# Register loads for two slots at a time in the expert stage of a language-model tower

### What does this kernel compute?

```python
flat = hidden_states.reshape(B * S, H)
probs = softmax(flat @ router_w.T)
topk_probs, topk_idx = top_k(probs, 2)            # 2 of 8 experts
running = 1 + (1 - 0.9) * (probs.sum(axis=0) - 1) + 0.01
balanced = topk_probs / running[topk_idx]
balanced = balanced / balanced.sum(axis=-1, keepdims=True)
h = silu(einsum('th,eih->tei', flat, w1))         # 512 hidden
outs = einsum('tei,ehi->teh', h, w2)
sel = take_along_axis(outs, topk_idx[:, :, None], axis=1)
combined = (sel * balanced[..., None]).sum(axis=1)
h = h_before + combined
```

### What does the change do?

The helper loads a given number of table entries from a given slot on, two at each of its new calls. SyncE and GpSimd call it ahead of each pair of slots. VectorE calls it ahead of w1_now for the numbers of the next pair, and in the loop once more in a group's first pair, ahead of w2_now, since the register numbers that the pass before loaded belong to another pass. The table of landing counts held two values for each slot, of which one was read; it now holds one.

```diff
-        earlier_tab = sb("earlier_tab", [1, SLOTS, 2], I32)
+        earlier_tab = sb("earlier_tab", [1, SLOTS], I32)
...
-        def numbers(eng, kind, table, g, count, low, high):
-
-            if isinstance(g, int):
-                count = min(count, table.shape[1] // (SLOTS // VB) * (SLOTS // VB - g))
+        def numbers(kind, table, g, n, count, low, high):
+
             return nc.values_load_multi_w_load_instructions(
-                table[0:1, bass.ds(table.shape[1] // (SLOTS // VB) * g, count)], engines=(kind,), min_val=low, max_val=high)[1]
+                table[0:1, bass.ds(VB * g + n, count)], engines=(kind,), min_val=low, max_val=high)[1]
...
             def load_group(g):
-                first = numbers(sp, mybir.EngineType.SP, first_tab, g, VB, 0, E * R + (SPARE - 1) * P)
-                for n in range(VB):
-                    load_rows(g, n, first[n])
+                for n in range(0, VB, 2):
+                    first = numbers(mybir.EngineType.SP, first_tab, g, n, 2, 0, E * R + (SPARE - 1) * P)
+                    load_rows(g, n, first[0])
+                    load_rows(g, n + 1, first[1])
...
             def add_group(g):
-                counts = numbers(pool, mybir.EngineType.Pool, earlier_tab.rearrange("p s n -> p (s n)"), g, 2 * VB, 16,
-                                 8 * SLOTS)
-                for n in range(VB):
-                    add_results(g, n, counts[2 * n + (n + 1) % 2])
+                for n in range(0, VB, 2):
+                    counts = numbers(mybir.EngineType.Pool, earlier_tab, g, n, 2, 16, 8 * SLOTS)
+                    add_results(g, n, counts[0])
+                    add_results(g, n + 1, counts[1])
...
                 total(g, n)
                 total(g, n + 1)
+                if n == 0 and not (isinstance(g, int) and g == 0):
+                    e[:] = numbers(mybir.EngineType.DVE, expert_tab, g, 0, 2, 0, E - 1)
                 second_weights(g, n, e[n])
                 inverse(g, n)
                 inverse(g, n + 1)
                 second_weights(g, n + 1, e[n + 1])
                 share_of(g, n, e[n])
                 share_of(g, n + 1, e[n + 1])
-                if n + 3 < len(e):
+                if not isinstance(g, int) or VB * g + n + 3 < SLOTS:
+                    e += numbers(mybir.EngineType.DVE, expert_tab, g, n + 2, 2, 0, E - 1)
                     shifted_by(lambda g, k: first_weights(g, k, e[n + 2]), g, n, -2)
                     shifted_by(lambda g, k: first_weights(g, k, e[n + 3]), g, n + 1, -2)
...
             def expert_group(g):
-                e = numbers(dve, mybir.EngineType.DVE, expert_tab, g, VB + 2, 0, E - 1)
+                e = []
                 if isinstance(g, int) and g == 0:
+                    e = list(numbers(mybir.EngineType.DVE, expert_tab, 0, 0, 2, 0, E - 1))
                     first_weights(0, 0, e[0])
                     first_weights(0, 1, e[1])
                     earlier_counts()
...
-                odd = earlier_tab[:, :, 1:2].rearrange("p s n -> p (s n)")
-                dve.tensor_scalar(odd, half_f[:], 16.0, None, ALU.mult).then_inc(earlier_ready, 1)
+                dve.tensor_scalar(earlier_tab[:, 0:SLOTS:2], half_f[:, 0:SLOTS:2], 16.0, None, ALU.mult).then_inc(earlier_ready, 1)
...
-                even = earlier_tab[:, :, 0:1].rearrange("p s n -> p (s n)")
-                dve.tensor_scalar(even, earlier_f, 16.0, None, ALU.mult).then_inc(earlier_ready, 1)
+                dve.tensor_scalar(earlier_tab[:, 1:SLOTS:2], earlier_f[:, 1:SLOTS:2], 16.0, None, ALU.mult).then_inc(earlier_ready, 1)
```

### What did one profiled run look like?

One profiled execution on the slowest core, in us unless ns is written; L12 is line 12 of the kernel. 1 busy time (PEld: TensorE's weight loads), 2 busy tenths in 40 slices (PEclk: granted clock), 3 DMA queues, 4 the chain that ended last, 5 costly groups with the idle time before them and its releaser, 6 DMA issues.

```text
span 1748.1 us, 51562 instructions
## 1 busy us (share of the span) xinstructions
PE 1625.0 (93%) x17554; PEld 1439.7 (82%) x17554; DVE 1316.3 (75%) x4649; ACT 1125.2 (64%) x4626; POOL 1064.6 (61%) x1313
## 2 busy tenths in 40 slices
PE   3899999999999999999999999999749999999997
PEld 2688888888888888888888888888649888988986
DVE  1688888888888888888888888888655655555553
ACT  1687888888888888888888888888522222222221
POOL 2356676666666666667666666666425655655655
PEclk9999999999999999999999999999969999999999
DMA  7000000000000010000000000000023434434443
GB/s 266 8 11 20 25 25 21 25 23 23 22 26 23 20 27 23 20 25 25 20 26 23 22 22 26 23 20 25 22 64 58 69 59 64 65 60 61 63 62 40
DMA packets 63817, 67.91 MB, mean 39 GB/s; under 512 B 9857, under 2 KB 59522, under 8 KB 63362
## 3 DMA queue, kind: packets, MB, share of 16 engines
q0 software_dynamic: 28800, 32.85, 11.5%
q1 hardware_dynamic: 34242, 32.05, 6.1%
q10 hardware_dynamic: 576, 0.41, 0.1%
HBM read 30.02 MB, written 35.27 MB: 37 GB/s over the span
## 4 chain that ended last, share of the span: by engine, by line
POOL 29%; PE 24%; issue 19%; DMA 12%; DVE 10%; DVEq 3%; ACT 1%; POOLq 1%; SPq 1%; ACTq 0%
DMA regions<-xs,slot 8%; PE ps L901 6%; POOL h_ring L508 5%; PE ps L881 5%; POOL xs L540 4%; POOL regions L550 4%; POOL xg L483 3%; PE ps L888 3%; DVEq L399 3%; DMA out<-prob,dest 2%; POOL sd L504 2%; POOL sd L511 2%; POOL kb_lo L523 2%; POOL h_ring L495 2%; POOL x L490 2%
## 5 line engine op out<-in xcount | busy, mean ns | idle before, releaser
L943 ACT ACTIVATE prob<-ps,nmax 128x128 f32<-128x128 f32 x1536 | 542.9, 386 | 37.5 <-DVE nmax L1144 36.8
L943 ACT ACTIVATION_READ_ACCUMULATOR prob<-ps,nmax 128x1 f32 x1536 | 347.1, 226 | 0.0
L675 PE MATMUL ps<-id_sb,prob 128*128 128x128 f32 x1536 | 239.6, 281 | 28.9 <-DVE y L1172 14.0
L1071 ACT ACTIVATE prob<-ps 128x512 f32<-128x512 f32 x102 | 60.8, 596 | 299.5 <-PE ps L888 299.5
L605 POOL DMA_INDIRECT out<-prob,dest x136 | 219.3, 1613 | 43.8 <-issue 22.6
L1144 DVE TENSOR_REDUCE nmax<-ps 128x4 f32<-128x512 f32 (+1 forms) x256 | 235.9, 947 | 13.0 <-PE ps L662 13.0
L675 PEld LDWEIGHTS ps<-id_sb,prob 128*128 128x128 f32 x1536 | 175.8, 143 | 69.5 <-issue 26.4
L1155 DVE TENSOR_TENSOR prob<-prob,rsum 128x1024 f32<-128x1024 f32 x128 | 171.1, 1337 | 2.2
L603 POOL TENSOR_TENSOR ptick_sb<-half_sb 128x1 f32<-128x1 f32 x136 | 64.8, 476 | 156.3 <-DVE prob L1504 85.1
L934 ACT ACTIVATE prob2T<-ps 128x512 f32<-128x512 f32 x192 | 115.2, 601 | 59.6 <-PE ps L675 59.6
L881 PE MATMUL ps<-prob,w_now 128*128 128x128 f32 x1088 | 135.9, 279 | 18.6 <-DVE w_now L1488 18.6
(11 more groups left out here) (235 smaller groups left out, 4898.9 us busy)
## 6 DMA issues: line engine op xcount, KB each, us to landing
xr<-regions SPq DMA_DIRECT2D x136, 100.5 KB, 2.0
m_sb<-in_m SPq DMA_DIRECT2D x2, 3072.0 KB, 15.5
out<-h_ring SPq DMA_DIRECT2D x64, 96.0 KB, 1.7
out<-prob,dest POOLq DMA_INDIRECT x136, 3.5
regions<-xs,slot POOLq DMA_INDIRECT x128, 2.6
w_sb<-in_w SPq DMA_DIRECT2D x2, 576.0 KB
xg<-in_emb,idx_sb POOLq DMA_INDIRECT x64, 3.4
regions<-zero_rows SPq DMA_DIRECT2D x1, 804.0 KB, 5.1
```

The source lines that it names most:

```text
L675: mm = pe_.transpose(dst[:, n * P:(n + 1) * P], src[:, 4 * part + n, :], id_sb[:])
L943: e = act.activation(dst[:, h, :], bank[:, n * P:(n + 1) * P], ACT.Exp, bias=nm[:, h:h + 1], accum_out=ls[:, h:h + 1])
```

### How fast was the old version?

| | |
|---|---|
| median of 3 runs | 1763.27 us (1762.0 to 1764.53) |
| profiled execution | 1749.88 us, span 1748.1 us |
| mean granted TensorE clock | 0.986 |
| expert stage in the span | from about 1293 us to 1748 us |
| TensorE busy, 1611 to 1714 us | 98.25 us of 103 |
| VectorE busy, 1611 to 1714 us | 58.94 us of 103 |
| GpSimd busy, 1611 to 1714 us | 60.70 us of 103 |

### What happened to the run time?

The edit saved 1.4% of the run time.

| | before | after |
|---|---|---|
| median of the timed runs | 1761.16 us (6 runs, 1758.98 to 1764.53) | 1735.66 us (6 runs, 1728.9 to 1740.43) |
| ratio, with 95% interval | | 0.9855 (0.9832 to 0.9877) |
| profiled execution | 1749.88 us, span 1748.1 us | 1728.9 us, span 1726.7 us |
| TensorE busy, 1611 to 1714 us | 98.25 of 103 us | 103.00 of 103 us |
| expert stage, from TensorE's first up multiplication to the end | 448.8 us | 424.5 us |

What follows compares the result with a forecast made beforehand. TensorE was taken to set the expert stage's pace, waiting on VectorE at group starts. From 1763.3 us, 16 us came off (15 us at boundaries, about 1 us at the stage's start), giving 1747 us, range 1741 to 1756.

Steps and rivals of the forecast that it cites:

- TensorE sets the pace and waits at the groups' starts for VectorE's register loads: Expert stage: pairs start every 6.07 us, 7.41 us at group starts, awaiting w1_now's copy behind VectorE's 4.16 us idle.
- The loads in the ordinary pairs cost nothing: Four loads per group between share and w1_now: copy starts about 1.2 us later, ends before TensorE's start; no cost.
- What a load of two costs, and so what is left at a boundary: VectorE at group starts: 1.7 us per load, about 3.3 us for two; copy 0.8 to 1.1 us earlier.
- How many boundaries, and how much each costs: Group starts in the expert stage: 16 boundaries, each costing 1.34 us before the change, 21 us in all.
- The start of the stage: First row transfer waits for two of SyncE's registers instead of eight, gaining about 1 us.
- GpSimd's loads: GpSimd's 1.07 us load for each pair falls into its wait for earlier additions to land; zero effect.
- The slower case that was named: VectorE's work plus load exceeds 6.07 us per pair: 0.5 us for 68 pairs, 1782 us; slower by over 0.2%: 0.06.

### Why the prediction had the direction and the place right and the size too small

**The main cause.** Before, VectorE loaded ten registers in one block at each start of a group of eight slots, 4.16 us in which it did nothing else, and TensorE waited for the copy of the next pair's weights into w1_now behind it. Its step, from one pair's first up multiplication to the next pair's, was 7.41 us there and 6.17 us behind it in place of two of 6.07 us, 1.45 us at each of the 15 starts of the loop's groups, 21.8 us in all. After, no group's start in the loop costs TensorE that time, and its waits for that copy fell from 18.6 us to 0.3 us. With VectorE's loads changed alone the kernel took 1741.12 us against 1762.27 us, 21 us less, of the 25.5 us of the whole change; with everything but VectorE's loads changed it took 1755.79 us, 2 to 8 us less, and had 18.9 us of those waits.

**TensorE sets the pace and waits at the groups' starts for VectorE's register loads: right.** With the block cut to 1.39 us by leaving out the bounds check, and groups of eight kept, TensorE's steps were 6.07 us at all but one of the groups' starts and the time was 1740.2 us. In the kernel before itself the last group, which loads eight entries, has a block of 3.08 us and a step of 6.06 us. What counts is how much register work stands in one piece ahead of w1_now, not how many slots it serves.

**The loads in the ordinary pairs cost nothing: right.** The forecast put the copy's start 1.2 us later and still in time. Such a pair now starts it at 1407.97, with TensorE's next start at 1410.69, and that step is 6.06 us.

**What a load of two costs, and so what is left at a boundary: wrong, and the largest miss.** The forecast took the 1.07 us of the ten-entry table load for a load of two as well, came to 1.7 us for each and 3.3 us for the two ahead of w1_now, and expected a gain of 0.95 us for each boundary. The table load took 0.54 us with two entries and a whole load 1.31 us, 2.6 us for the two; the copy ends at about 1404.15 (its start at 1403.59 and half of the 1.03 us for two copies, and a little more), 0.47 us before TensorE needs it, and all 1.45 us are gained. A sign of it was at hand before the result: the last group loads only eight entries, and the minimum in the row of VectorE's loads was 607 ns beside a median of 1067.

With a third load of two entries put there, 3.9 us in all, TensorE's steps were 0.9 us and 0.1 us longer at each of the 15 boundaries. Between 2.6 us (nothing lost, 0.47 us spare) and 3.9 us (1.0 us lost) the 3.3 us of the forecast would by estimate have lost some 0.3 us: 3.3 less 2.6 and the spare 0.47, and 0.1 us in the step behind. That lies within the 0.2 to 0.5 us that the forecast left standing (1.34 less 0.8 to 1.1), so its picture of the boundary was sound and the price it put in was not.

**How many boundaries, and how much each costs: two small misses that partly cancel.** The forecast counted 16 boundaries of 1.34 us. There are 15, since the last group, which is written out, has neither the loop's branch nor the ninth and tenth entry, and showed no longer step; and each cost 1.45 us, as the step behind the long one is 6.17 us and not 6.07. Together with the price this is 21.8 us where the forecast had 15.

**The start of the stage: right in kind, too small.** One microsecond was forecast. From SyncE's first table load to TensorE's first up multiplication the traces show 6.25 us before and 4.65 us after, 1.6 us gained with six registers fewer before the first row transfer. That is firm: every kernel with SyncE's loads of eight took 6.2 to 6.3 us there, and every one with its loads of two 4.5 to 4.7 us. The step from the first pair to the second is shorter by another 0.7 us (5.86 to 5.12), but the three other kernels with SyncE's loads of two have 5.65 to 5.80 us there, so most of that is not the change's.

**GpSimd's loads: put at zero, and nothing shows otherwise.** With everything but VectorE's loads changed the loop took as long as before. From TensorE's last pair to the end the changed kernel took 18.8 us and the kernel before 20.3, 1.5 us less. The other traces don't bear that out: two kernels that had GpSimd's load of sixteen entries took 19.6 and 19.8 us there, and three that had its loads of two took 18.9, 19.5 and 20.5 us. That GpSimd's part shortens the end is not shown.

Without that 1.5 us and the 0.7 us of the first step, the boundaries (22 us) and the start (1.6 us) make some 23.5 us of the 25.5 us between the medians, whose ratio allows 22 to 30 us.

The slower case that was named, loads that don't fit into an ordinary pair, did not come: with two loads in a group's first pair and one in each other, the loop's steps are 6.07 us, but for two of 6.14 and 6.17 us.

### What carries over to other kernels?

Price a group of register loads by its pieces as the trace shows them, the table load by its number of entries and the instructions behind it by register, and look at the shortest one in the row and not only at the median. Then hold the longest unbroken block on each engine against the spare time behind it: here 2.6 us of loads ahead of a copy cost nothing and 3.9 us cost 1.0 us at each group's start, and in the kernel before a block of 3.08 us cost nothing where one of 4.16 us cost 1.45 us. More register work in total (five loads for one) is free when each piece fits into a wait; leaving out a bounds check that the data make needless brought about as much (22 us by the medians, 14 to 26 by the interval) with one edit.

### What did the runs show of the hardware that was not expected?

- A table load into registers gets longer with its entries in a jump: on VectorE 0.54 us with two, 0.61 us with eight (one load, the last group's) and 1.07 us with ten; on GpSimd 0.53 us with two and 1.07 us with sixteen; on SyncE 0.51 us with two and 0.59 us with eight. The Trainium skill, page "DMA: Bandwidth & Descriptors", section "Latency and other measured facts", gives about 600 ns as the floor of such a load; the loads of up to eight entries agree to within 0.1 us, most of them a little below it (so the shortest median here, 0.51 us, is what holds), and the load of ten took nearly twice that.
- The instructions behind the load belong to the bounds check. In the kernel before (line 399) they are:

```profile
L399 POOLq FUSED_REGOPS  x272: 147/147/181, 1302.9 to 1722.6; - x136
...
L399 DVEq FUSED_REGOPS  x168: 183/183/206, 1293.6 to 1713.0; - x168
```

  Each register costs VectorE 0.28 us from one to the next (0.18 us for this one, 0.02 us for the assertion, the rest between them). With VectorE's check left out it had none. The same instruction takes 147 ns on GpSimd and SyncE and 183 ns on VectorE, a ratio of 1.24. The Trainium skill, page "Advanced Engine Details and Errata", section "Clock Domains", has VectorE's sequencer at 0.96 GHz and the others' at 1.2 GHz; by that rule the ratio is 1.25, and the trace agrees.
- Of two ten-entry loads in one pair the first took 1.08 us and the second 2.3 to 2.4 us, at all 15 boundaries. Two loads of two entries in the same places took 0.53 us each. The cause is open.
- The first stage, the same code in all these kernels, ended at different times: TensorE's first up multiplication started between 1299 and 1316 us in the seven profiled executions. A span alone would have put the kernel with VectorE's part alone (1746.1 us) level with the kernel before (1748.1 us).
